# Attention and sorted experts on one core: the last two batches' routing moved in between the first expert slots

## The chip, the core and the metric

The kernel runs on one core of a Trainium2 chip. Such a core has five engines with a queue of instructions each: TensorE (PE, matrix products into the PSUM banks), VectorE (DVE), ScalarE (ACT), GpSimd (POOL) and the sync engine (SP, here a queue of transfers). An engine works through its queue in order and waits at semaphores that other engines raise. The metric is the device time of one execution in microseconds (us), the median of several.

## The reference

Sixteen batches of 512 tokens with 128 features pass one layer: attention on a normalised input, added to the input, then a mixture of eight experts, added again.

```python
x = x + attention(layernorm(x), W)        # softmax over scores with k >= q; zeros masked
x = x + ffn(layernorm(x), ...)
# ffn: one of 4 groups per token (macro), both of its 2 experts weighted (micro)
macro = sigmoid(xf @ macro_w); mv, mi = top_1(macro) / (sum + 1e-9)
micro = sigmoid(einsum('td,gde->tge', xf, micro_w)); uv, ui = top_2(micro) / (sum + 1e-9)
w = macro_full[:, :, None] * micro_full
h = silu(x @ gate_w) * (x @ up_w)         # per expert, 256 wide
out = einsum('te,tef,efd->td', w, h, down_w)
```

So each token goes to one group of two experts, which are 512 wide together.

## The kernel before, in words

**Attention.** A batch is four tiles of 128 tokens. The attention is a pipeline over steps k; in one step every engine works at stages of several batches (batch k's scores, batch k-1's softmax, batch k-2's weighing of values, batch k-3's routing, and so on). The order inside a step is written out by hand in each engine's `step`; `attention_steps` runs k from -3 to 17. On GpSimd a step has `scatter(k-5)`, `deviations2(k-3)` and `residual(k-1)`.

**Routing of a batch n**, in the order of its dependencies: `attend` (TensorE, the last attention product, into `ps_o`), `residual` (GpSimd, two operations: for tokens with every score masked the mean of the values, plus the input), `new_x` (VectorE, four operations, the new row into `row`), `stats2`, `meanvar_2`, `variance2` (VectorE), `deviations2` (GpSimd, a power), `transpose_x2` (TensorE turns the rows into `ps_tr`, bank 0), `copy_x2T` (ScalarE), `logits` (TensorE), `scale_logits` (VectorE), `exp_logits` (ScalarE), a chain of small operations on VectorE that picks the group and the weights, `positions` (TensorE, a prefix count), `place_rows` (VectorE), and `scatter` (GpSimd, four indirect transfers that put the rows, sorted by group, into a scratch tensor `sorted_rows` in memory). There are three buffers for `row`, so `new_x` of batch 15 waits until `scatter` of batch 12 has landed.

**Expert slots.** The sorted rows are worked off in 67 slots of 128 rows of one group. SP loads a slot's rows (`rowin`, eight buffers). GpSimd's `normalise` makes `yn`; TensorE turns it ("turning of the row tile") into `ps_y`, which is bank 0 too; ScalarE copies it, rounded, to `yh`, VectorE takes the rest to `yl`. TensorE then has, in slot s and in this order: the turning of row tile s+1, the gate product G of slot s (three products of 512 columns), the turning of `hid` of slot s-1 (four), the up product U of slot s (three), the down product D of slot s-2 (eight). ScalarE has per slot `yh`, the silu of G (`act_g`) and the rounded copy `hh` of the turned `hid`; VectorE has `yl`, `hl` (what the rounding left), `hid` (two operations) and the output (two). GpSimd sends the output with an indirect transfer. In the text, G(3) is the gate product of slot 3.

The first 37 slots are filled from batches 0 to 9 and their table (`first_table`) is made during the attention; the other slots need the table that follows the last batch (`last_ends` to `last_slots`, VectorE). So the slots can run while the last batches are still being routed. `expert_steps` calls, for the first `TAIL_SLOTS` slots, a function `tail(s)` of each engine behind that engine's work of slot s; there stand the pieces of the routing of batch 15, and the last table.

Around the change the order on TensorE is: the attention's last step (k = 17), `transpose_x2` of batch 15, `positions` of batch 14, the turning of row tile 0, `logits` of batch 15 (`tail(-1)`), slot 0. VectorE and ScalarE have the same work in step 17 and behind it; GpSimd has `normalise` for slots 0 and 1, `deviations2(15)`, `scatter(13)`, three more `normalise`, `scatter(14)`, and then per slot a `normalise`, a send, and in slots 5 to 8 one transfer of `scatter(15)`.

## Time and profile before

| | us |
|---|---|
| time, median of 3 runs | 409.37 (408.24 to 410.43) |
| profiled execution | 411.65 |
| its span, first to last instruction | 409.8 |
| TensorE busy in the span | 373.1 (91%) |
| VectorE, GpSimd, ScalarE busy | 312.7, 251.5, 226.3 |
| mean granted clock of TensorE | 0.956 |

The trace has starts and durations of single instructions, and in brackets how long an engine stood before one and which engine and line ended that. TensorE's products overlap, so a row's duration is longer than the distance to the next row. The granted clock is the part of full speed that TensorE got.

### The profile page before, as it was taken

How to read it: one execution, taken by the hardware profiler on the slowest of the kernel's cores; microseconds unless marked ns; L12 is line 12 of the kernel's file. 1: busy time of each engine (PE TensorE's matmuls, PEld its weight loads, DVE VectorE, ACT ScalarE, POOL GpSimd, SP SyncE). 2: the span in 40 equal slices, each digit the busy share in tenths (PEclk: the TensorE clock that was granted, in tenths of full speed). 3: DMA queues.
4: the chain of work that ended last, by engine and by line, in shares of the span. 5: the costliest groups of instructions: out<-in, count | busy, mean ns of one | idle time of the engine just before them, and what ended most of it. 6: DMA issues, size and time to landing. Idle time of an engine off the chain costs nothing. (4 is left out here: it accounts for less than half of the span.)

```text
span 409.8 us, 9280 instructions
## 1 busy us (share of the span) xinstructions
PE 373.1 (91%) x2315; PEld 294.5 (72%) x2315; DVE 312.7 (76%) x1400; ACT 226.3 (55%) x577; POOL 251.5 (61%) x305
## 2 busy tenths in 40 slices
PE   5679989999999999894999999999999999999980
PEld 4446657777777777673678888888878888888860
DVE  3298999999999988885498877777777777777750
ACT  3358778788887887652544444444445454544420
POOL 5179758888888887775735845454544545454430
PEclk9969999999999999995599999999999999999995
DMA  9902112222223110020101211111121111111100
GB/s 236 314 8 74 48 31 80 85 90 91 81 88 99 59 61 29 29 80 25 48 21 54 68 54 40 56 42 54 53 62 49 53 38 48 45 51 40 39 22 7
DMA packets 36897, 26.14 MB, mean 64 GB/s; under 512 B 4711, under 2 KB 34792, under 8 KB 36848
## 3 DMA queue, kind: packets, MB, share of 16 engines
q1 hardware_dynamic: 31840, 16.69, 15.1%
q0 software_dynamic: 4192, 8.66, 6.0%
q8 instruction: 22, 0.36, 0.4%
q10 hardware_dynamic: 816, 0.20, 0.3%
q14 instruction: 27, 0.22, 0.2%
HBM read 16.40 MB, written 9.33 MB: 63 GB/s over the span
## 5 line engine op out<-in xcount | busy, mean ns | idle before, releaser
L502 POOL DMA_INDIRECT out_dram<-outb,rowin x67 | 68.1, 1016 | 91.0 <-DVE outb L1132 86.9
L1113 DVE TENSOR_TENSOR hl<-bank,hh 128x512 fp32r<-128x512 f32 x67 | 46.3, 691 | 46.9 <-ACT hh L645 46.7
L1376 PE MATMUL bank<-wds,hh 128*128 x268 | 73.0, 324 | 1.1 <-DVE outb L1132 1.1
L433 POOL DMA_INDIRECT sorted_rows<-row,place x64 | 63.1, 986 | 17.4 <-issue 16.1
L1325 PE MATMUL bank<-wguh,yh 128*128 x134 | 65.5, 489 | 0.0
L634 ACT ACTIVATE yh<-bank 128x128 fp32r<-128x128 f32 x67 | 18.6, 278 | 74.8 <-PE bank L1338 74.8
L1121 DVE SCALAR_TENSOR_TENSOR hid<-act_g,rowin,bank 128x256 f32<-128x256 f32 x134 | 57.9, 473 | 2.1 <-PE bank L1327 2.0
L639 ACT ACTIVATE act_g<-bank 128x512 f32<-128x512 f32 x67 | 40.1, 598 | 30.7 <-PE bank L1327 30.7
L1327 PE MATMUL bank<-wguh,yl 128*128 x134 | 54.3, 405 | 0.0
L1376 PEld LDWEIGHTS bank<-wds,hh 128*128 128x128 f32 x268 | 51.0, 190 | 4.2 <-issue 1.2
L1326 PE MATMUL bank<-wgul,yh 128*128 x134 | 54.1, 404 | 0.0
L1177 PE MATMUL bank<-xnT,qT 128*128 128x512 f32 (+3 forms) x128 | 47.1, 452 | 6.6 <-DVE negmax L678 6.2
L1197 PE MATMUL bank<-probsT,xn 128*128 128x512 f32 (+3 forms) x128 | 46.1, 442 | 0.5 <-ACT probsT L551 0.4
L1378 PE MATMUL bank<-wds,hl 128*128 x201 | 45.1, 224 | 0.0
L1355 PE MATMUL bank<-ident,hid 128*128 128x128 f32 x268 | 42.5, 281 | 1.4 <-DVE hid L1121 1.4
L1355 PEld LDWEIGHTS bank<-ident,hid 128*128 128x128 f32 x268 | 29.1, 142 | 19.1 <-issue 16.6
L544 ACT ACTIVATE probs<-negs,negmax 128x512 f32<-128x512 f32 (+1 forms) x64 | 35.7, 557 | 11.7 <-DVE negmax L678 11.5
L645 ACT ACTIVATE hh<-bank 128x512 fp32r<-128x512 f32 x67 | 39.8, 594 | 3.4 <-PE bank L1355 3.3
L1378 PEld LDWEIGHTS bank<-wds,hl 128*128 128x128 f32 x201 | 38.6, 192 | 3.0
L551 ACT ACTIVATE probsT<-bank 128x512 f32<-128x512 f32 (+1 forms) x64 | 27.8, 436 | 19.4 <-PE bank L1189 18.2
L497 POOL TENSOR_SCALAR yn<-rowin 128x128 f32<-128x128 f32 x67 | 29.9, 446 | 6.5 <-DMA rowin<-sorted_rows 2.9
L670 DVE TENSOR_SCALAR zmask<-bank 128x512 f32<-128x512 f32 (+1 forms) x64 | 30.9, 483 | 1.7 <-PE bank L1179 0.9
(163 smaller groups left out, 854.1 us busy)
## 6 DMA issues: line engine op xcount, KB each, us to landing
rowin<-sorted_rows SPq DMA_DIRECT2D x67, 68.0 KB, 1.9
xin<-in_L_attn_x_dram SPq DMA_DIRECT2D x16, 256.0 KB, 2.9
xres<-in_L_attn_x_dram SPq DMA_DIRECT2D x16, 256.0 KB
out_dram<-outb,rowin POOLq DMA_INDIRECT x67, 2.4
wgu<-in_L_ffn_gate_w_dram SPq DMA_DIRECT2D x4, 256.0 KB, 6.2
wgu<-in_L_ffn_up_w_dram SPq DMA_DIRECT2D x4, 256.0 KB, 6.0
wd<-in_L_ffn_down_w_dram SPq DMA_DIRECT2D x4, 256.0 KB, 6.2
sorted_rows<-row,place POOLq DMA_INDIRECT x64
```

Of the source, the lines that this page charges most:

```text
L433: nc.gpsimd.indirect_dma_start(out=scratch, out_offset=bass.IndirectOffsetOnAxis(ap=place[n.buf][:, i:i + 1], axis=0), in_=row[n.buf][:, i ...
L502: nc.gpsimd.indirect_dma_start(out=out_d.rearrange("b s d -> (b s) d"), out_offset=bass.IndirectOffsetOnAxis(ap=rowin[s.buf][:, TOKEN:TOKE ...
L1113: nc.vector.tensor_tensor(hl[n.buf % 2][:, :], ps_ht[:, :], hh[n.buf % 2][:, :].bitcast(F32), ALU.subtract).then_inc(hl_done, 1)
L1121: nc.vector.scalar_tensor_tensor(out=hid[s.buf % 2][:, e * F:(e + 1) * F], in0=act_g[s.buf % 2][:, e * F:(e + 1) * F], scalar=rowin[s.buf] ...
L1177: nc.tensor.matmul(ps_s[i % 2][:, 0:WIDTH[i]], qT[n.buf][:, i * P:(i + 1) * P], xnT[n.buf][:, i * P:S], start=True, stop=False)
L1197: mm = nc.tensor.matmul(ps_z[:, 0:(j + 1) * P], xn[n.buf][:, j, :], probsT[m][:, 0:(j + 1) * P], start=m == 0, stop=m == NT - 1)
L1325: nc.tensor.matmul(out, hi, whi, start=start, stop=False)
L1326: nc.tensor.matmul(out, hi, wlo, start=False, stop=False)
L1327: return nc.tensor.matmul(out, lo, whi, start=False, stop=stop)
L1355: last = nc.tensor.transpose(ps_ht[:, c * P:(c + 1) * P], hid[n.buf % 2][:, c * P:(c + 1) * P], ident[:, :])
L1376: last = nc.tensor.matmul(ps_out[:, 0:2 * D], hi, wdc, start=c == 0, stop=c == NC - 1)
L1378: nc.tensor.matmul(ps_out[:, 0:D], lo, wdc[:, 0, :], start=False, stop=False)
```

## The change

The attention's steps end at k = 16 on four engines and at k = 15 on GpSimd. What step 17 did for batches 13 to 15, and the routing behind it, is written out: TensorE does the attention of batch 15 in `tail(-1)`, directly in front of slot 0, and the turning of row tile 0 comes before `logits(14)`. The routing of batches 14 and 15 goes into `tail(0)` to `tail(13)`, the last table into `tail(14)` to `tail(17)`; `TAIL_SLOTS` becomes 20. `residual` of batch 15 leaves GpSimd; VectorE does it with four operations (`last_residual`). GpSimd scatters batch 13 behind five `normalise`, batch 14 in slots 5 to 8, batch 15 in slots 12 to 15. The banks of G and U change (2 and 4, 3 and 1). The rows of batch 15 are turned in slot 1, once three `yl` are made; the turning of row tile 3 waits for `copy_x2T(15)` and stands behind G(2).

```diff
-    TAIL_SLOTS = 18
+    TAIL_SLOTS = 20
-        ps_y, ps_g, ps_u, ps_ht, ps_out = bank[0], bank[1:3], bank[3:5], bank[5], bank[6]
+        ps_y, ps_g, ps_u = bank[0], (bank[2], bank[4]), (bank[3], bank[1])
+        ps_ht, ps_out = bank[5], bank[6]
...
-        def attention_steps(step):
+        def attention_steps(step, last):
             for k in STEPS:
-                step(Turn(R1, 0, k))
+                if k <= last:
+                    step(Turn(R1, 0, k))
+
+        n11, n12, n13, n14, n15 = (Turn(R1, 0, n) for n in range(B - 5, B))
...
-            for s in range(2):
+            scatter(n11)
+            deviations2(n13)
+            scatter(n12)
+            deviations2(n14)
+            for s in range(AHEAD):
                 normalise(Turn(R2, 0, s))
-            deviations2(Turn(R1, 0, B - 1))
-            scatter(Turn(R1, 0, B - 3))
-            for s in range(2, AHEAD):
-                normalise(Turn(R2, 0, s))
-            scatter(Turn(R1, 0, B - 2))
+            scatter(n13)
             for s in range(3 * R2 - AHEAD):
                 normalise(Turn(R2, 0, s + AHEAD))
                 send(Turn(R2, 0, s))
+                if s == 2:
+                    deviations2(n15)
                 if s == 5:
-                    scatter_ready(Turn(R1, 0, B - 1))
+                    scatter_ready(n14)
                 if 5 <= s < 5 + NT:
-                    scatter_tile(Turn(R1, 0, B - 1), s - 5)
+                    scatter_tile(n14, s - 5)
+                if s == 12:
+                    scatter_ready(n15)
+                if 12 <= s < 12 + NT:
+                    scatter_tile(n15, s - 12)
...
-            attention_steps(step)
-
-            act.wait_ge(consts, N_CONST)
-
-            nc.scalar.activation(silu_first[:, :], ones[:, 0:1], ACT.Silu)
+            attention_steps(step, B)
...
             def tail(s):
+                if s == -1:
+                    exp_logits(n14)
+                    act.wait_ge(consts, N_CONST)
+
+                    nc.scalar.activation(silu_first[:, :], ones[:, 0:1], ACT.Silu)
                 if s == 1:
-                    exp_logits(Turn(R1, 0, B - 1))
-
+                    copy_x2T(n15)
+                if s == 8:
+                    exp_logits(n15)
+
+            copy_zT(n15)
             expert_steps(act, step2, tail)
...
+            def last_residual(n):
+                dve.wait_ge(masked_found, n.count(1, 1))
+                dve.wait_ge(vt_done, n.count(1, 1))
+                dve.wait_ge(x1_step, (n - R1).count(X1, X1))
+                dve.wait_ge(res_in[n.buf], n.round * 16 + 16)
+                for i in range(NT):
+                    nc.vector.scalar_tensor_tensor(out=resid[n.buf][:, i, :], in0=vtot[n.buf][:, :],
+                                                   scalar=u512[n.buf][:, i:i + 1], in1=xres[n.buf][:, i, :],
+                                                   op0=ALU.mult, op1=ALU.add).then_inc(last_resid, 1)
+
             def new_x(n, i):
                 if i == 0:
                     dve.wait_ge(x1_step, n.count(X1, 2))
-                    dve.wait_ge(resid_step, n.count(RES, RES))
+                    if n.off == B - 1:
+                        dve.wait_ge(last_resid, NT)
+                    else:
+                        dve.wait_ge(resid_step, n.count(RES, RES))
...
-            variance2(Turn(R1, 0, B - 1))
-            count_batch(Turn(R1, 0, B - 2))
-            weigh_part(Turn(R1, 0, B - 2), 0)
-            weigh_part(Turn(R1, 0, B - 2), 1)
+            micro_of_pick(n13)
+            position_of_pick(n13)
+            variance2(n14)
+            micro_scores(n13)
...
+            weights(n13)
+            add_count(n13)
+            last_residual(n15)
+            pick_part(n14, 0)
 
             def tail(s):
-                if 0 <= s <= 2:
-                    pick_part(Turn(R1, 0, B - 1), s)
-                if 3 <= s <= 4:
-                    weigh_part(Turn(R1, 0, B - 1), s - 3)
-                if s == 6:
+                if s == -1:
+                    for i in range(NT):
+                        new_x(n15, i)
+                if 0 <= s <= 1:
+                    pick_part(n14, s + 1)
+                if s == 2:
+                    stats2(n15)
+                if s == 3:
+                    meanvar_2(n15)
+                    note_tokens(n15)
+                    variance2(n15)
+                if 4 <= s <= 5:
+                    weigh_part(n14, s - 4)
+                if s == 7:
+                    pick_part(n15, 0)
+                if 9 <= s <= 10:
+                    pick_part(n15, s - 8)
+                if 11 <= s <= 12:
+                    weigh_part(n15, s - 11)
+                if s == 14:
                     last_ends()
...
+                if n.off == B - 1:
+                    pe.wait_ge(yl_done, 3)
                 for i in range(NT):
                     last = nc.tensor.transpose(ps_tr[:, i * P:(i + 1) * P], row[n.buf][:, i, 0:D], ident[:, :])
...
-            transpose_x2(Turn(R1, 0, B - 1))
-            positions(Turn(R1, 0, B - 2))
-
-            pe.wait_ge(wl_done, 2 * G)
-            pe.wait_ge(first_table, FIRST_TABLE)
-            pe.wait_ge(s_masked, B * NT)
-            pe.wait_ge(x2T_done, B)
+            weigh(n15, 0)
+            transpose_probs(n15, 2)
+            weigh(n15, 1)
+            transpose_x2(n14)
+            positions(n13)
+            transpose_probs(n15, 3)
+            weigh(n15, 2)
+            weigh(n15, 3)
+            pe.wait_ge(x2T_done, B - 1)
...
-                if slot_live(s, -1):
-                    n = s + 1
-                    pe.wait_ge(yn_done, n.count(1, 1))
-                    nc.tensor.transpose(ps_y[:, 0:P], yn[n.buf][:, :], ident[:, :]).then_inc(yT_ready, 1)
+                if slot_live(s, -1) and s.off != 2:
+                    transpose_rows(s + 1)
...
+                if s.off == 2:
+                    pe.wait_ge(x2T_done, B)
+                    transpose_rows(s + 1)
...
             def tail(s):
                 if s == -1:
-                    logits(Turn(R1, 0, B - 1))
-                if s == 3:
-                    positions(Turn(R1, 0, B - 1))
-                if s == 5:
+                    logits(n14)
+                    attend(n15)
...
+                if s == 1:
+                    transpose_x2(n15)
+                if s == 4:
+                    positions(n14)
+                if s == 6:
+                    logits(n15)
+                if s == 11:
+                    positions(n15)
+                if s == 13:
                     count_all()
```

On TensorE, from the last weighing products of the attention to the first gate product, the order before is (`xn0` and `probsT`: weighing; `wcent`: `logits`; `wqkv,zT`: `attend`; `row0`: `transpose_x2`; `pick2` and `carry2`: `positions`; `yn0`: row tile 0; `wguh`: G):

```order
L1197 MATMUL bank1<-probsT3,xn0 128x128
L1221 MATMUL bank7<-wcent,x2T 128x12 x4
L1260 MATMUL bank6<-wqkv,zT 128x128 x4
L1209 MATMUL bank0<-ident,row0 128x128 x4
L1164 MATMUL bank7<-pick2,before 128x16
L1165 MATMUL bank7<-carry2,ones 128x16
...
L1338 MATMUL bank0<-ident,yn0 128x128
L1221 MATMUL bank7<-wcent,x2T 128x12 x4
L1321 TENSOR_LOAD slot_group
...
L1338 MATMUL bank0<-ident,yn1 128x128
...
L1325 MATMUL bank1<-wguh,yh0 128x512
```

and in the changed kernel:

```order
L1251 MATMUL bank1<-probsT3,xn0 128x128
L1391 MATMUL bank0<-ident,yn0 128x128
L1277 MATMUL bank7<-wcent,x2T 128x12 x4
L1316 MATMUL bank6<-wqkv,zT 128x128 x4
L1379 TENSOR_LOAD slot_group
...
L1391 MATMUL bank0<-ident,yn1 128x128
...
L1383 MATMUL bank2<-wguh,yh0 128x512
```

The turning of row tile 0 moved in front of `logits(14)` and `attend(15)`; `transpose_x2(15)`, `positions(14)` and the second `logits` are gone from between the attention and G.

On GpSimd, around the scatter of batch 12 (`row0,place0`), the order before is (`halfneg`: `deviations2`; `resid0`: `residual(15)`; `yn0`: `normalise`):

```order
L429 TENSOR_TENSOR row1<-row1,halfneg 128x4
L453 TENSOR_TENSOR resid0<-vtot0,u512_0 128x512
L457 TENSOR_TENSOR resid0<-resid0,xres0 128x512
L433 DMA sorted_rows<-row0,place0 33664x136 x4
L429 TENSOR_TENSOR row2<-row2,halfneg 128x4
L497 TENSOR_SCALAR yn0<-rowin0 128x128
```

and in the changed kernel:

```order
L434 TENSOR_TENSOR row1<-row1,halfneg 128x4
L438 DMA sorted_rows<-row0,place0 33664x136 x4
L434 TENSOR_TENSOR row2<-row2,halfneg 128x4
L502 TENSOR_SCALAR yn0<-rowin0 128x128
L502 TENSOR_SCALAR yn1<-rowin1 128x128
```

The two operations of `residual(15)` are gone; the four transfers stand directly behind `deviations2(13)`.

## Rows read from the trace of the kernel before

**Rows 1.** TensorE's timeline in the slots: start, duration, engine, line, operation, idle before.
```profile
206.85 0.63 PE L1355 MATMUL bank<-ident,hid 128*128 128x128 f32 x4 [0.73 <-DVE hid L1121]
...
208.94 0.18 PE L1164 MATMUL bank<-pick,before 128*128 128x16 f16 x1
...
212.01 0.47 PE L1325 MATMUL bank<-wguh,yh 128*128 x1
...
212.87 0.63 PE L1355 MATMUL bank<-ident,hid 128*128 128x128 f32 x4
...
214.04 0.27 PE L1376 MATMUL bank<-wds,hh 128*128 x1
...
235.61 0.48 PE L1325 MATMUL bank<-wguh,yh 128*128 x1
```

**Rows 2.** Busy time by stretch, all engines: stretch, length, engines, granted clock, transfers.
```profile
172.00:176.00 4.00, 2.45 (x24) 2.06 (x23) 3.98 (x31) 2.50 (x9) 3.27 (x4) 1.00 0.18 64
185.00:186.00 1.00, 0.00 (x0) 0.00 (x0) 0.00 (x0) 0.00 (x0) 0.97 (x2) 1.00 0.50 144
186.00:187.00 1.00, 0.00 (x0) 0.00 (x0) 0.69 (x4) 0.24 (x1) 0.97 (x3) 0.54 0.06 9
195.00:200.00 5.00, 4.16 (x12) 2.77 (x11) 1.34 (x5) 1.25 (x3) 4.25 (x6) 0.50 0.12 42
```

**Rows 3.** TensorE's timeline from the last weighing to G of slot 0.
```profile
182.03 1.02 PE L1197 MATMUL bank<-probsT,xn 128*128 128x256 f32 x4
182.89 0.96 PE L1221 MATMUL bank<-wcent,x2T 128*128 128x12 f32 x8
183.74 1.16 PE L1260 MATMUL bank<-wqkv,zT 128*128 128x128 f32 x8
189.17 1.11 PE L1209 MATMUL bank<-ident,row 128*128 128x128 f32 x4 [4.27 <-DVE row L749]
...
194.08 0.79 PE L1325 MATMUL bank<-wguh,yh 128*128 x1
```

**Rows 4.** GpSimd's timeline in the same stretch.
```profile
178.72 1.27 POOL L457 TENSOR_TENSOR resid<-resid,xres 128x512 f32<-128x512 f32 x1
180.16 1.06 POOL L433 DMA_INDIRECT sorted_rows<-row,place  x1 [0.17 <-issue]
...
185.04 1.05 POOL L429 TENSOR_TENSOR row<-row,halfneg 128x4 f32<-128x4 f32 x1
186.10 0.88 POOL L497 TENSOR_SCALAR yn<-rowin 128x128 f32<-128x128 f32 x2
```

**Rows 5.** VectorE's timeline in the same stretch.
```profile
176.87 0.16 DVE L843 TENSOR_TENSOR row<-msel,wtop 128x8 f32<-128x8 f32 x1
...
182.23 0.23 DVE L769 TENSOR_SCALAR row<-row 128x4 f32<-128x4 f32 x1
...
186.18 0.21 DVE L777 TENSOR_TENSOR slog<-bank,row 128x48 f32<-128x48 f32 x1 [2.84 <-POOL row L429]
...
187.72 0.61 DVE L749 SCALAR_TENSOR_TENSOR row<-bank,rlive,resid 128x128 f32<-128x128 f32 x2 [0.69 <-DMA sorted_rows<-row,place]
```

**Rows 6.** ScalarE's timeline: the exponential's two table loads, and a full slot.
```profile
201.10 1.28 ACT L561 ACT_TABLE_LOAD   x1
...
204.11 0.60 ACT L639 ACTIVATE act_g<-bank 128x512 f32<-128x512 f32 x1
...
225.42 0.59 ACT L645 ACTIVATE hh<-bank 128x512 fp32r<-128x512 f32 x1
...
227.81 0.60 ACT L639 ACTIVATE act_g<-bank 128x512 f32<-128x512 f32 x1 [0.44 <-PE bank L1327]
```

**Rows 7.** The sync engine's timeline: loads of the first eight slots' rows.
```profile
175.87 8.46 SPq L356 DMA_DIRECT2D rowin<-sorted_rows  x8
```

**Rows 8.** VectorE's busy time over the four operations `pick_part(15, 1)`.
```profile
202.67:203.71 1.04, 0.94 (x6) 0.77 0.22 71
```

**Rows 9.** VectorE's timeline in a slot without a routing piece.
```profile
217.16 0.69 DVE L1113 TENSOR_TENSOR hl<-bank,hh 128x512 fp32r<-128x512 f32 x1 [0.80 <-ACT hh L645]
```

More of the change, by code:

```diff
@@ L248, in preln_attention_moe_kernel @@
         resid_step = sem("resid_step")
+        last_resid = sem("last_resid")
         x1_step = sem("x1_step")
@@ L488, in lower_weights @@
                                         ALU.subtract).then_inc(wl_done, 1)
-            attention_steps(step)
+            attention_steps(step, B - 1)
             def normalise(s):
@@ L620, in step @@
                     copy_probsT(k - 1, 3)
-            attention_steps(step)
-            act.wait_ge(consts, N_CONST)
-            nc.scalar.activation(silu_first[:, :], ones[:, 0:1], ACT.Silu)
+            attention_steps(step, B)
             def step2(s):
@@ L1007, in first_part @@
                                                    in1=rowsum1[:, :], op0=ALU.mult, op1=ALU.add).then_inc(first_table, 1)
-            attention_steps(step)
+            attention_steps(step, B)
             def after(done):
@@ L1302, in step @@
                     transpose_probs(k - 1, 1)
-            attention_steps(step)
+            attention_steps(step, B)
             def count_all():
@@ L1329, in _, with transpose_rows @@
             loaded = {}
+            def transpose_rows(n):
+                pe.wait_ge(yn_done, n.count(1, 1))
+                nc.tensor.transpose(ps_y[:, 0:P], yn[n.buf][:, :], ident[:, :]).then_inc(yT_ready, 1)
             def step2(s):
@@ L1382, in tail @@
                 if s == -1:
-                    logits(Turn(R1, 0, B - 1))
-                if s == 3:
-                    positions(Turn(R1, 0, B - 1))
-                if s == 5:
+                    logits(n14)
+                    attend(n15)
+                    pe.wait_ge(wl_done, 2 * G)
+                    pe.wait_ge(first_table, FIRST_TABLE)
+                    pe.wait_ge(s_masked, B * NT)
+                if s == 1:
[7 more added lines that the diff above has]
+                if s == 13:
                     count_all()
```

13 lines of the change are left out of this document (10 added, 3 removed).

## Prediction

> **What bounds the kernel now.** I read the busy shares by stretch first, then TensorE's timeline from the last attention product to the first slot, then the engine that each wait names, last the regular slots.
>
> The reader is to see three things. (1) In the slots TensorE is the bound: a slot lasts (235.61 - 212.01) / 8 = 2.95 us, G 0.86, the turning of hid and U together 1.17, D about 0.95 [rows 1], and there is no idle entry. What the start loses is therefore not given back later: the run ends as much sooner as the slots start sooner. (2) Between attention and slots TensorE stands: nothing done in 185 to 187, where the granted clock goes from 1.00 to 0.54, and 0.50, the level of 1.2 GHz, still in 195 to 200 [rows 2]. The last attention product ends at 183.74 + 1.16 = 184.90; then come 4.27 us idle until new_x of batch 15, and G of slot 0 starts at 194.08 [rows 3]. (3) The chain behind it runs over GpSimd. residual(15) ends at 178.72 + 1.27 = 179.99, only then come the four scatters of batch 12, 180.16 to 185.04, then deviations2(14) until 186.09 [rows 4]; VectorE's scale_logits(14) waits 2.84 us for that, and new_x(15) another 0.69 for the landing of those scatters [rows 5].
>
> **The change, part by part.** The profiled execution is 411.65 us long, its span 409.8; the median is 409.37. I sum against the profiled one and take off the difference of 2.28 at the end.
>
> The start. Without residual(15) on GpSimd, scatter(12) can start when weights(12) are there, 176.87 + 0.16 = 177.03, so at 177.1 instead of 180.16. Four take 180.16 to 185.04 = 4.9 [rows 4], so they end at 182.0. deviations2(14) then needs variance2(14), which ends at 182.23 + 0.23 = 182.46 [rows 5]: 182.5 to 183.55. normalise(0), 0.44 (two take 0.88 [rows 4]), ends at 184.0. TensorE's last weighing product ends at 182.03 + 1.02 = 183.05 [rows 3], and the turning of row tile 0 now stands next in its queue: a new wait of 1.0 us for GpSimd, with logits(14) and the last attention product queued behind it. They take 182.89 to 183.74 = 0.85 and 1.16 [rows 3], so the attention ends at 186.1, 1.2 later than before. In that time ScalarE copies yh(0) and VectorE makes yl(0) behind scale_logits(14), at about 185.7. G of slot 0 starts at 186.2 instead of 194.08: 7.9 sooner. What is late next after new_x is thus normalise(0), and behind it yl(0).
>
> The four operations of last_residual are new on VectorE, and the trace has none like them. The nearest rows are new_x, 0.61 for two [rows 5]; four are 1.1 us, from 183.5 to 184.6, while VectorE would wait for logits(14) until 185.0 (before, it stood 2.84 there). I take 0. At the worst they are not covered at all, 1.1; a gain there is excluded, as VectorE had none of this work.
>
> Slots 0 to 4. Before, from G(0) to G(5): 212.01 - 194.08 = 17.9. After, step by step, with the full-clock durations of [rows 1]:
> Slot 0 has G and U alone, 1.6. ScalarE has its exponential and a table load of 1.28 (as in [rows 6]) in front of yh(1), so yl(1) comes at 187.9, about when U(0) ends (187.8). The slot's group number is read behind that wait and no longer under other work. No row shows that alone: the SP queue takes 8.46 / 8 = 1.06 for a reading and a transfer's issue together [rows 7], an upper end; the lower is 0, and I take 0.3. G(1) at 188.2.
> Slot 1: G, then hid(0), which waits for the silu of the first G and ends at 189.0; turning, U until 190.4, the turning of x2(15) 0.4 (hidden, since yl(2) is late anyway): yl(2) stands on VectorE behind hid(0) and the piece of four routing operations, 202.67 to 203.71 = 1.0 us [rows 8], so it comes at 190.3, plus 0.3 to 0.6 for the second exposed reading and the turning: G(2) at 191.2.
> Slot 2: a second new wait, row tile 3 behind the copy of x2T(15). Behind it in TensorE's queue stand the turning of hid(1), U and D, and ScalarE's yh(3) waits for it. The copy starts when ScalarE is free, about 191.0, and ends under G(2) (until 192.0), so I take 0; uncovered it is the copy's time, 0.6 (the same size as the silu of [rows 6]), as the other end. hid(1) costs 0.4: it is late by the delayed yl(2). G(3) at 194.5.
> Slots 3 and 4: 2.95 each, plus 0.15 each for hid, plus 0.2 for positions(14) (its first product shows 0.18 [rows 1]): G(5) at 200.9; with rounding I take 201.2.
> That is 10.8 before 212.01.
>
> After slot 5. logits(15) in slot 6, 0.85, has TensorE to itself: cost 0.85. positions(15) 0.2. The exponential of batch 15 now falls in slot 8, when the slots are full. From the first table load to the next silu it takes 201.10 to 204.11 = 3.01 us. In a full slot ScalarE has 225.42 + 0.59 to 227.81 = 1.80 free there [rows 6], so silu is 1.2 late, and hh, hl, hid and the turning after it too; that ring has no slack (hl waits 0.80 for hh, so VectorE has that much free [rows 9], but ScalarE's part of the ring starts when its input is there). I take 1.2; before, the same excursion cost TensorE 0.73 in a slot that was not full [rows 1], the low end, and 1.2 + 0.8 is the high end. The routing pieces: VectorE's free 0.80 per slot [rows 9] holds all but the 1.0 of the four-operation piece: 0.3 with rounding for batch 15, and stats2, four row statistics of new_x's width, about at the bound: 0. Sum after slot 5: +2.55, of which before has none.
>
> The Trainium skill, page "ScalarE: Activation LUTs", section "What ACT_TABLE_LOAD costs", speaks against this move: every switch costs, beside the load of about 1283 ns, a drain of about 1380 ns. The rows agree with the load alone: the exponential starts right at the end of the 1.28 us load, and both loads with an exponential and a copy fit in 3.01. By the page the excursion would be longer by an estimated 2.8 us and the time 403.9 (an estimate from that page); by the row it stays 401.1.
>
> The banks of G and U are permuted and every product keeps size and partner: 0 either way. GpSimd's sends: scatter(14) and (15) now run between two groups of four sends, as scatter(15) alone did; normalise runs five slots ahead, which hides a lag of a microsecond. deviations2(15), 1.05, stands before normalise(8), but its reader is slot 7. Cost 0; without that lead, 1 us each.
>
> Sum: -10.8 + 0.85 + 0.2 + 1.2 + 0.3 = -8.25, and I take -8.3. Profiled 403.3; the median 409.37 - 8.3 = 401.1.
>
> **The rivals.**
> B, the first slots run with no waits at all and the excursion hides: five slots cost 3 x 2.95 + 1.6 + 2.4 + 0.2 = 13.05 instead of 15.0, and the excursion and the piece nothing: -8.3 - 1.95 - 1.5 = -11.7, so 397.7. For it: the walk counts every latency once. Against it: yl(1) and yl(2) stand behind named work.
> C, VectorE becomes the bound: eleven routing pieces in slots 0 to 12 stand in front of yl and hl. Most have four to six operations and no reciprocal; from the 1.0 of the four-operation piece [rows 8] I estimate 0.75 on average. If only 0.4 of the free 0.80 serves (yh or hh come at the wrong moment), the excess is 11 x 0.35 = 3.9, of which 0.3 is in the sum: -8.3 + 3.6 = -4.7, so 404.7. For it: VectorE's 0.80 of slack [rows 9] is an entry of one slot without a piece. Against: before, table pieces of the same kind stood in slots 6 to 9 without an idle entry on TensorE.
> D, the early start doesn't come: scatter(12) still ends at 185, normalise(0) at 186.5, and two steps of TensorE's work are now queued behind it. G(0) at 188.7, 2.5 later than in the forecast, and 3.5 us of standing bring back the low clock, and with it the first five slots as before, 17.9 instead of 15.0: -8.3 + 2.5 + 2.9 = -2.9, so 406.5. Against: scatter(12)'s four conditions are all met at 177.1.
> E, slower: TensorE's clock falls in the short waits before and in slots 0 to 2 and stays at 1.2 GHz while pieces hold the slots up. G's first product shows 0.79 at the low level [rows 3] against 0.47 [rows 1], so a slot of 2.95 costs 2.0 to 2.9 more, say 2.5; from 3.3 slots on this eats the whole gain, and at six slots the time is 401.1 + 15 = 416. For it: before, the clock fell in the second microsecond after the attention [rows 2]. Against: nothing at all followed there, while in 172 to 176 TensorE worked only 2.45 of 4 us, at 1.00 [rows 2]; here the longest wait is 1.0.
> The Trainium skill, "TensorE: Matmul & The Clock Gate", section "A second HAM failure mode: psum-queue depth-cycling", states E's rule: short pauses between groups of products can make the clock swing between its levels. No stretch here shows it with pauses under 1 us.
>
> **How the numbers follow.** Forecast 0.55 (its own range 399.0 to 403.5), B 0.12, C 0.20, D 0.08, E 0.05. The range 398.5 to 405.2 leaves out half of B, the later part of C, D and E. A measurement tells about 0.5% from no change, 2.05 us: under 407.3 is faster. The forecast, B, C and half of D lie there, 0.91; same 0.05; slower 0.04.
>
> **What would show it.** In the profile after: TensorE's wait for yn before the last attention product about 1 us; no 4-us wait for new_x; G(0) near 186 and G(5) near 201; a granted clock of 1.00 from 180 on; one wait for hid of about 1 us behind the exponential's table loads, in slot 9 or 10; otherwise slots of 2.95. A clock of 0.5 after 184, scatter(12) later than 178, or slots of over 3.2 with VectorE never idle would make it wrong.

## The result and the profile after

Four executions of the changed kernel took 403.32 to 405.01 us, median 404.12; beside them the kernel before took 408.85. The ratio is 0.9879, 95% interval 0.9838 to 0.992: the change makes the kernel faster by 0.8 to 1.6%. A repeat with more executions gave 403.53 against 409.7, ratio 0.9852 (0.9837 to 0.9867), 6.2 us less between the medians. The forecast was 401.1: the sign and the range (398.5 to 405.2) hold, but it lies 3.0 us under the first median and 2.4 under the repeat's; the forecast's own range (399.0 to 403.5) ends where the repeat lies and leaves the first median out.

The profiled execution took 403.37 (span 401.5, mean granted clock 0.975). TensorE's timeline from the last weighing to slot 0, answering [rows 3]: start, duration, engine, line, operation, idle before. The last four lines, from later slots, are G(5), the turning of hid(9), G(11) and G(18).

```profile
182.17 0.49 PE L1251 MATMUL bank<-probsT,xn 128*128 128x128 f32 x2
184.36 0.30 PE L1391 MATMUL bank<-ident,yn 128*128 128x128 f32 x1 [1.70 <-POOL yn L502]
184.50 1.02 PE L1277 MATMUL bank<-wcent,x2T 128*128 128x12 f32 x8
185.37 1.14 PE L1316 MATMUL bank<-wqkv,zT 128*128 128x128 f32 x8
186.97 0.47 PE L1391 MATMUL bank<-ident,yn 128*128 128x128 f32 x1 [0.46 <-issue]
187.09 0.79 PE L1383 MATMUL bank<-wguh,yh 128*128 x1
...
202.46 0.48 PE L1383 MATMUL bank<-wguh,yh 128*128 x1
...
219.89 0.63 PE L1418 MATMUL bank<-ident,hid 128*128 128x128 f32 x4 [1.05 <-DVE hid L1175]
...
222.35 0.49 PE L1383 MATMUL bank<-wguh,yh 128*128 x1
...
243.20 0.49 PE L1383 MATMUL bank<-wguh,yh 128*128 x1
```

The 4.27 us in front of the turning of batch 15's rows are gone. In their place TensorE waits 1.70 for `yn` of row tile 0, with `logits(14)` and the attention product queued behind it, and 0.46 more with nothing to wait for ("issue") between the attention product and row tile 1. The new wait for `hid`, 1.05, is that behind the table loads.

GpSimd's timeline in the same stretch, answering [rows 4]:

```profile
177.76 1.03 POOL L438 DMA_INDIRECT sorted_rows<-row,place  x1 [1.23 <-issue]
...
182.59 1.06 POOL L434 TENSOR_TENSOR row<-row,halfneg 128x4 f32<-128x4 f32 x1
183.65 2.52 POOL L502 TENSOR_SCALAR yn<-rowin 128x128 f32<-128x128 f32 x5
```

The scatter of batch 12 starts at 177.76 instead of 180.16 and deviations2(14) follows at 182.59. VectorE's timeline, answering [rows 5]:

```profile
183.34 1.66 DVE L763 SCALAR_TENSOR_TENSOR resid<-vtot,u,xres 128x128 f32<-128x128 f32 x4
185.55 0.21 DVE L805 TENSOR_TENSOR slog<-bank,row 128x48 f32<-128x48 f32 x1 [0.56 <-PE bank L1277]
185.68 0.28 DVE L1162 TENSOR_TENSOR yl<-bank,yh 128x128 fp32r<-128x128 f32 x1
```

The four operations of last_residual end at 185.0, and VectorE still stands 0.56 for `logits(14)`: they are covered. G(0) starts 1.13 us behind the end of yl(0) (185.68 + 0.28 to 187.09): something other than yl held it. Half of that is the attention product, which runs until 186.51; then come the 0.46 in which TensorE stands.

Busy time by stretch, answering [rows 2] (stretch, length, PE, PEld, DVE, ACT, POOL, granted clock, transfers):

```profile
186.00:188.00 2.00, 1.54 (x8) 1.26 (x7) 1.29 (x5) 1.72 (x4) 1.51 (x3) 0.72 0.03 11
188.00:190.00 2.00, 2.00 (x7) 1.43 (x6) 0.07 (x1) 0.60 (x1) 1.63 (x2) 0.50 0.23 67
192.00:200.00 8.00, 7.76 (x48) 6.12 (x46) 7.03 (x24) 3.95 (x9) 1.46 (x2) 1.00 0.01 4
```

The clock fell all the same, to the level of 1.2 GHz, from 186.9 to 190.3 by the trace's record of the clock, which is 3.4 us (in the kernel before 17.1, from 186.1 to 203.2), and was then back at 1.00 through the slots.

ScalarE's timeline around the exponential of batch 15, answering [rows 6]:

```profile
214.14 1.28 ACT L572 ACT_TABLE_LOAD   x1
215.44 0.24 ACT L572 ACTIVATE elog<-slog 128x48 f32<-128x48 f32 x1
215.59 0.26 ACT L641 ACTIVATE yh<-bank 128x128 fp32r<-128x128 f32 x1
215.86 1.28 ACT L646 ACT_TABLE_LOAD   x1
217.16 0.60 ACT L646 ACTIVATE act_g<-bank 128x512 f32<-128x512 f32 x1
```

From the first load to the silu it is 3.02 us, as before.

### The profile page after: what moved, and what is told of

Read it like the earlier page. It is cut to its first block and busy times, and to the rows that moved or that the text cites. A ratio compares the mean times of both kernels' runs of the same rounds, so it can differ in the third digit from the quotient of the medians.

```text
span 401.5 us, 9284 instructions
## 1 busy us (share of the span) xinstructions
PE 368.4 (92%) x2315; PEld 291.2 (73%) x2315; DVE 313.7 (78%) x1404; ACT 226.1 (56%) x577; POOL 248.8 (62%) x303
## 5 line engine op out<-in xcount | busy, mean ns | idle before, releaser
L1439 PE MATMUL bank<-wds,hh 128*128 x268 | 72.1, 321 | 1.1 <-DVE outb L1186 1.1
L1231 PE MATMUL bank<-xnT,qT 128*128 128x512 f32 (+3 forms) x128 | 46.1, 444 | 6.6 <-DVE negmax L693 6.1
```

The lines of the kernel that those rows point to most:

```text
L1231: nc.tensor.matmul(ps_s[i % 2][:, 0:WIDTH[i]], qT[n.buf][:, i * P:(i + 1) * P], xnT[n.buf][:, i * P:S], start=True, stop=False)
L1439: last = nc.tensor.matmul(ps_out[:, 0:2 * D], hi, wdc, start=c == 0, stop=c == NC - 1)
```

## The experiments

Each ratio is against the kernel before, run on the same chip. The runs are spread over three chips, on which the kernel before took 409.70, 409.56 and 409.28; so differences of a few tenths between medians of different chips say nothing. Two runs without an edit came first, to see what an ordinary execution of each kernel looks like.

**The kernel before again.**

> The kernel before, unchanged. Between the two profiles shown the gain is 8.3 us, between the medians 4.7. Theory: single executions of one kernel differ by how long TensorE's clock stays at 1.2 GHz in the gap before the slots and at the ends (before: 408.2 to 411.7), so the profile of before was a long one. Expected here: median 408.5 to 409.5, and in the new profile a distance from the last attention product (183.7) to G(5) that is 1 to 3 us shorter than the 28.3 of the first, with a shorter stretch at the low clock. Rival: the executions differ in the attention or the late slots (loads of rows), then the distance to G(5) is 28.3 again within 0.3.

Measured 409.76 against 409.7, ratio 1.0006 (0.9988 to 1.0023). TensorE's timeline: attention product, `transpose_x2(15)`, `positions(14)`, `logits(15)`, G(0), G(5), G(18).

```profile
183.56 1.16 PE L1260 MATMUL bank<-wqkv,zT 128*128 128x128 f32 x8
188.19 1.11 PE L1209 MATMUL bank<-ident,row 128*128 128x128 f32 x4 [3.47 <-DVE row L749]
190.10 0.17 PE L1164 MATMUL bank<-pick,before 128*128 128x16 f16 x1 [0.80 <-DVE carry L701]
...
191.30 1.85 PE L1221 MATMUL bank<-wcent,x2T 128*128 128x12 f32 x8 [0.52 <-DVE posm L658]
...
193.25 0.79 PE L1325 MATMUL bank<-wguh,yh 128*128 x1
...
211.02 0.48 PE L1325 MATMUL bank<-wguh,yh 128*128 x1
...
249.29 0.48 PE L1325 MATMUL bank<-wguh,yh 128*128 x1
```

The wait for new_x is 3.47 here and 4.27 in [rows 3]; G(0) comes 0.83 sooner. From the attention product to G(5) it is 27.46 us instead of 28.27, so 0.8 shorter, a little under what the theory asked for. The span is 407.7 instead of 409.8: besides the 0.83, about 0.2 of that lies in slots 0 to 4, 0.4 at slot 36 and 0.8 behind the last gate product. The execution on which the prediction summed was thus a long one, and 0.83 of its excess lies at exactly the place that the change removes.

**The changed kernel again.**

> The changed kernel, unchanged. Theory: as in the first profile, last attention product to G(5) 17.1 us (185.4 to 202.5), the low clock for about 3.5 us around G(0); the time 403.3 to 405.0 with two groups 1.6 us apart, which differ in the length of the low clock at the start of the slots. Rival: the two groups differ elsewhere (slot 36, the attention's first steps), with the distance to G(5) unchanged.

Measured 403.53 (402.92 to 403.74), ratio 0.9852 (0.9837 to 0.9867). The same rows in its timeline:

```profile
183.99 0.30 PE L1391 MATMUL bank<-ident,yn 128*128 128x128 f32 x1 [1.71 <-POOL yn L502]
...
185.15 1.14 PE L1316 MATMUL bank<-wqkv,zT 128*128 128x128 f32 x8
...
186.87 0.63 PE L1383 MATMUL bank<-wguh,yh 128*128 x1
...
202.22 0.47 PE L1383 MATMUL bank<-wguh,yh 128*128 x1
...
242.87 0.49 PE L1383 MATMUL bank<-wguh,yh 128*128 x1
```

There are no two groups of times, but the distance from the attention product to G(5) is 17.07, as the theory had it. Between these two profiles, G(0) is 6.38 sooner, G(5) 8.80, G(18) 6.42, and the span 6.6 shorter. This pair is the base of what follows.

**Row tile 0 behind logits(14).** The turning of row tile 0 goes between `logits(14)` and the attention product, last_residual behind yl(0).

```diff
-            last_residual(n15)
...
                 if s == -1:
+                    last_residual(n15)
...
-                if slot_live(s, -1) and s.off != 2:
+                if slot_live(s, -1) and s.off not in (-1, 2):
...
                     logits(n14)
+                    transpose_rows(n0)
                     attend(n15)
```

> The changed kernel with two moves: on TensorE the turning of row tile 0 stands between logits(14) and the last attention product instead of ahead of both, and on VectorE last_residual stands behind yl(0) instead of ahead of it. Theory (the new waits in front of G(0) are 1.70 us for yn(0) and 0.46 for the group number): logits(14) fills the wait, yl(0) comes at about 185.0 under the attention product, G(0) at about 185.6 instead of 187.1, and with under 1 us of standing the clock stays at 2.4 GHz: 1.5 + 1 = 2 to 3 us faster than the changed kernel, 401 to 402. Rival: hid(0), the table load and the routing pieces set the pace of slots 0 to 3 anyway, then G(5) stays and the time is that of the changed kernel within 0.5.

Measured 402.46 (401.53 to 404.04), ratio 0.9819 (0.9803 to 0.9835): 1.07 less than the repeat, on the same chip. That is about half of what the theory had; the clock was to stay at 2.4 GHz, and it fell for 3.4 us as before. The profiled execution is the longest of the five, 404.04.

```profile
184.27 0.33 PE L1392 MATMUL bank<-ident,yn 128*128 128x128 f32 x1 [0.72 <-POOL yn L502]
184.43 1.07 PE L1316 MATMUL bank<-wqkv,zT 128*128 128x128 f32 x8
186.39 0.32 PE L1392 MATMUL bank<-ident,yn 128*128 128x128 f32 x1 [0.90 <-POOL yn L502]
186.52 0.50 PE L1383 MATMUL bank<-wguh,yh 128*128 x1
```

The wait for yn falls from 1.71 to 0.72 because logits(14) now lies in it, but G(0) gains only 0.35: 0.90 opens behind the attention product. It is put down to yn, but the five yn were made from 183.77 on within 2.30, so yn(1) was there at about 184.7, and yl(0) ended at 185.23; what else stands there in TensorE's queue is the reading of the group number, behind the wait for yl(0). GpSimd's timeline in the same run shows a wait at slot 37 for the slot's rows, and SP's timeline what stands in front of that load:

```profile
296.04 0.44 POOL L502 TENSOR_SCALAR yn<-rowin 128x128 f32<-128x128 f32 x1 [4.16 <-DMA rowin<-sorted_rows]
```
```profile
286.30 4.11 SPq L378 DMA_DIRECT2D sorted_rows<-padrow  x4
```

SP writes four tiles of padding rows between the row loads of slot 36 and slot 37, and issues the load of slot 37 only when they have landed. So that load is late in every kernel with this block, in the kernel before too (normalise waits 2.54 in the run of it above). In the repeat the same wait is 2.34, and G(36) comes only 0.1 late:

```profile
294.96 0.44 POOL L502 TENSOR_SCALAR yn<-rowin 128x128 f32<-128x128 f32 x1 [2.34 <-DMA rowin<-sorted_rows]
```

Here it is 4.16, and G(36) comes 1.9 us late in this execution, because the row load itself took 3.57 from issue to landing, where the repeat's took 1.86.

**The group number ahead of the wait for yl.**

```diff
-                    pe.wait_ge(yl_done, s.count(1, 1))
                     g = loaded[isinstance(s.trip, int), s.off] = group_of(s)
+                    pe.wait_ge(yl_done, s.count(1, 1))
```

> The changed kernel with the reading of a slot's group number ahead of the wait for yl instead of behind it. In the profiles the turning of row tile 1 starts 1.0 us after yl(0) is done and that of slot 2's G 0.9 after yl(2), with 0.46 and 0.24 to 0.5 of it shown as waits for nothing else. Theory: the reading is what stands there, and ahead of the wait it is hidden: G(0) 0.5 and G(3) about 0.8 to 1.2 us earlier, 402.3 to 403.0 against 403.5. Rival: it is the handing over of yl, then nothing changes.

Measured 405.0 (404.36 to 406.9), ratio 0.9891 (0.9868 to 0.9913): slower than the repeat by 1.5, where 0.5 to 1.2 less was expected. Yet the edit did what it should at its place:

```profile
186.53 1.14 PE L1316 MATMUL bank<-wqkv,zT 128*128 128x128 f32 x8
...
187.53 0.54 PE L1383 MATMUL bank<-wguh,yh 128*128 x1
```

G(0) starts 1.00 behind the start of the attention product instead of 1.72 (186.87 - 185.15). The loss is elsewhere. The attention product itself comes 1.38 later, as the stretch 58 to 62, in the middle of the attention, ran near the low clock (here 0.57; 1.00 in the repeat):

```profile
58.00:62.00 4.00, 4.00 (x18) 3.05 (x18) 2.50 (x20) 2.84 (x10) 3.15 (x4) 0.57 0.01 3
```

But little of that is left later: G(0) is 0.66 behind the repeat, G(35) 0.18. The rest, 2.1 of the 2.2 us by which this execution's span is longer, comes at slot 36: normalise waited 4.32 us for the rows of slot 37, as the last padding took 3.56 from issue to landing (1.58 in the repeat). Whether the other executions of this kernel lost it at the same place isn't shown. Why the clock fell at 58 is not settled: a later run shows the same fall in one execution of another kernel.

**residual(15) back on GpSimd.**

```diff
             deviations2(n13)
+            residual(n15)
             scatter(n12)
...
+                    dve.wait_ge(resid_step, n.count(RES, RES))
...
-            last_residual(n15)
```

> The changed kernel with residual(15) back on GpSimd, two operations between deviations2(13) and scatter(12), and without last_residual on VectorE. Theory: scatter(12), deviations2(14) and normalise(0) come 2.3 to 2.5 us later, the turning of row tile 0, logits(14) and the last attention product stand behind them in TensorE's queue, and new_x(15) waits again for the landing of scatter(12): G(0) near 189.3, the time 2 to 3.5 us above the changed kernel, 405.5 to 407. So about a third to a half of the gain of 6.2 hangs on that move. Rival: the gain comes from the order on TensorE and the pieces in the slots alone, then 403.5 to 404.

Measured 406.23 (405.68 to 407.32), ratio 0.992 (0.9901 to 0.9938): 2.7 slower than the repeat. GpSimd's timeline shows why, in the first transfer of scatter(12):

```profile
179.84 1.06 POOL L438 DMA_INDIRECT sorted_rows<-row,place  x1 [0.16 <-issue]
```

The scatter is back at 179.84, TensorE's wait for yn(0) grows to 3.58, G(0) moves to 190.10 (+3.23), as the theory had it. So 2.7 of the 6.2 us belong to this one operation's place.

**TensorE kept busy, before and after.** Products whose output nobody reads fill TensorE's waits. In the kernel before: 16 behind the last attention product, 2 ahead of positions(14), 10 behind U(0). In the changed kernel: 7 in the wait for yn(0), 3 behind the attention product.

```diff
+            busy(7)
             pe.wait_ge(x2T_done, B - 1)
...
                     attend(n15)
+                    busy(3)
```

> The kernel before, with 28 products of no use on TensorE (into a free bank): 16 behind the last attention product, 2 ahead of positions(14), 10 behind U of slot 0. They keep TensorE working where it stood, and change no result. Theory: the low clock alone is the smaller part of the gain, since VectorE's and GpSimd's chain (scatter, new_x, deviations2, normalise(2) at 197.8) stands in the gap whatever the clock does: 1 to 2.5 us faster than before, 406.5 to 408. Rival: the gain of the change is mostly the clock, then this gives 4 us or more, 405 or less.

> The changed kernel with 10 products of no use on TensorE: 7 in the wait of 1.7 us for yn(0), 3 behind the last attention product. In the two profiles of the changed kernel the clock falls to 1.2 GHz at about 186.6 and is back at about 190. Theory A: that low stretch costs, since G and U of slot 0 take 2.75 us instead of 1.6 and hid(0) follows U(0): with the clock held up G(1) comes 1 us earlier and G(5) too, 402 to 403 against 403.5. Theory B: as in the kernel before, where keeping TensorE at work moved nothing (410.2 against 409.7), yl and the routing pieces on VectorE set the pace: the same within 0.5, 403 to 404.

Measured in the kernel before: 410.21, ratio 1.0009 (0.9995 to 1.0023), no gain, where theory and rival both had one. Its stretches:

```profile
190.00:192.00 2.00, 1.10 (x12) 0.94 (x12) 1.83 (x18) 1.28 (x3) 1.43 (x2) 1.00 0.00 0
192.00:200.00 8.00, 7.51 (x35) 6.79 (x35) 1.49 (x6) 0.93 (x3) 6.57 (x9) 0.57 0.13 44
```

The clock was held to 192.1 (187.6 without the products), and G(0) still came at 193.24 (193.25 without): there the chain over GpSimd and VectorE sets the gap, and the low clock in it costs nothing. Behind G(0) the run says nothing. The clock was at 0.5 from 192.1 to 199.0, and the 10 products behind U(0) ran 3.84 us in it, in front of G(1), which came 2.7 later than without them (G(5) 1.6 later). What the low clock costs in the first slots of the kernel before is therefore not shown.

In the changed kernel: 403.42 (402.98 to 406.44), ratio 0.9869 (0.9838 to 0.9899), no gain that the times can tell. But the profile has the clock at 1.00 where the repeat has 0.64, in this order:

```profile
186.00:190.00 4.00, 3.96 (x25) 2.96 (x23) 2.70 (x9) 2.69 (x6) 3.09 (x4) 1.00 0.11 35
```
```profile
186.00:190.00 4.00, 3.54 (x12) 2.64 (x11) 1.59 (x6) 2.21 (x5) 3.09 (x4) 0.64 0.11 35
```

Slots 0 to 4 took 14.15 (186.84 to 200.99) instead of 15.35. Of these 1.2 us 1.05 held to slot 35, and they were lost to one wait on GpSimd:

```profile
295.32 0.44 POOL L502 TENSOR_SCALAR yn<-rowin 128x128 f32<-128x128 f32 x1 [3.76 <-DMA rowin<-sorted_rows]
```

It isn't the early slots that lengthen this wait, for the paddings move with the slots: they follow slot 36's load, and start at 285.93 here against 286.95 in the repeat. (In the run without an exponential, further down, the slots come a little earlier still, and the wait is 2.42.) What is longer is the last padding's way to memory. Transfers from 289 to 293 here, and from 290 to 294 in the repeat (the letter q with a number is a queue; the last number of a padding line is the time from issue to landing):

```profile
q8 instruction: 1, 0.02, 1.9%
...
sorted_rows<-padrow SPq DMA_DIRECT2D x1, 68.0 KB, 3.1
```
```profile
sorted_rows<-padrow SPq DMA_DIRECT2D x1, 68.0 KB, 1.6
```

In that time a transfer of the program's own instructions, 16 KB on queue 8, ran here for 1.20 us, and none in the repeat. The same stands beside the late landings of the two runs above, for 1.21 and 0.88 us. The last section has the count over all traces.

**The paddings earlier, without and with the useless products.** SP writes one padding ahead of each of four row loads, slots 28 to 31, instead of all four ahead of slot 37's.

```diff
             for g in range(G):
                 ...
                 sp.dma_start(scratch[bass.ds(at, P), :], padrow[:, :]).then_inc(padded, 16)
+                load_rows(Turn(R2, 0, 3 * R2 + 4 + g))
...
```

> The changed kernel with one thing moved on SP: the four transfers of padding rows stand between the row loads of slots 28 to 31, and no longer in one piece ahead of the loads of slots 37 and later. Theory: where the slots come earlier, normalise of a slot near 37 waits for its rows, because SP issues that load only behind the four paddings and their landing; this wait (0.1 us longer than usual in the repeat of the changed kernel, 1.4, 1.9 and 2.2 us in three other runs) goes. Then no interval between two slots from 34 to 40 is over 3.4 us, and the time is 402.9 (402.0 to 403.4) against 403.5 of the repeat. Rival: the load waits for the scattered rows themselves or for a row buffer that is not free; then one interval there stays at 4 us or more, and the time stays at 403.5 or above.

> The changed kernel with the useless products of the earlier run (7 in the wait for yn(0), 3 behind the last attention product) and with the paddings moved as in the run beside it. Theory: the stretch at the low clock costs 1.2 us at the slots, and it did not show in the time because the wait for rows at slot 36 gave it back; with that wait gone it reaches the end: G(5) at 201.0, G(60) 1.0 to 1.3 ahead of the run beside it, and 1.0 to 1.3 us less time than that run, 401.8. Rival: the low clock costs nothing in the end because another wait, for the scattered rows or the last landing, takes its place: the same time as the run beside it within 0.4.

Measured: the paddings alone 403.28 (402.72 to 404.87), ratio 0.9856 (0.9825 to 0.9887), which can't be told from the repeat; with the useless products 401.81 (401.73 to 405.17), ratio 0.982 (0.9791 to 0.9849), 1.47 less; the two intervals overlap, but six of the seven executions are no longer than the shortest with the paddings alone. In both, normalise has no wait for rows around slot 37 any more: it starts right behind a send, slot by slot.

The profiles agree: slots 0 to 4 take 15.24 and 14.18, and from G(0) to the end it is 213.96 and 212.95, so 1.0 less. The low clock behind the attention thus costs 1.0 to 1.2 us by the profiles, and the wait for rows had hidden that. The profiled execution of the second kernel happens to be its longest, 405.17, with the clock low early in the attention, as in the run of the group number:

```profile
58.00:62.00 4.00, 4.00 (x15) 3.14 (x16) 2.60 (x20) 2.86 (x10) 3.15 (x4) 0.50 0.02 7
```

Four of the seven executions lie at 401.73 to 401.81. This is the shortest median of all kernels here.

**No exponential for batch 15.** A scaled copy (by 0) stands for it, so ScalarE loads no table in the slots; this leaves that batch's routing scores out of the computation.

```diff
-                    exp_logits(n15)
+                    act.wait_ge(log_scaled, n15.count(1, 1))
+                    act.wait_ge(picked, n14.count(PICK, 1))
+                    nc.scalar.activation(elog[:, :, :], slog[:, :, :], ACT.Copy, scale=0.0).then_inc(exp_done, 1)
```

> The changed kernel with the exponential of batch 15's routing in slot 8 replaced by a copy with scale 0, which leaves that batch's routing scores out (all its tokens go to one group) and needs no table load. Theory: the two table loads cost 1.5 us at slot 11 (G(11) stands 4.45 behind G(10) in place of 2.93), as silu, hh, hl and hid follow them in a ring without slack: slot 11 at 2.9 to 3.0, 1.3 to 1.6 us faster than the changed kernel, 402.0 against 403.5. Rival: the ring catches up in the next slots or another piece stands there instead, then less than 0.5. By the page of the Trainium skill that adds a drain to each load, "ScalarE: Activation LUTs", section "What ACT_TABLE_LOAD costs", the gain would be some 2.8 us more (an estimate from that page).

Measured 402.78 (402.25 to 405.23), ratio 0.9844 (0.9819 to 0.9868), 0.75 under the repeat, which can't be told from nothing, as the intervals overlap. In the profile the turning of hid(9) has lost its wait, and the interval from G(10) to G(11) is 3.34 instead of 4.39:

```profile
218.31 0.63 PE L1420 MATMUL bank<-ident,hid 128*128 128x128 f32 x4
```

The loads cost 1.05 at the slots, less than the 1.3 to 1.6 of the theory; the remaining 0.4 over a usual slot (2.92) has another cause, which was not looked for. The 1.1 us are still there at the last gate product (382.00 against 383.13); behind it this execution loses 0.9, its clock having fallen at 388.3, ahead of the last down product, and not at 391.9, behind it.

**The exponential on GpSimd, with the other edits.** Row tile 0 behind logits(14), the paddings earlier, and the exponential as a power of 1/e on GpSimd; the second kernel also reads the group number first.

```diff
...
+                    nc.gpsimd.tensor_tensor(elog[:, :, :], inve[:, :, :], slog[:, :, :], ALU.pow).then_inc(exp_done, 1)
...
```

> The changed kernel with three edits: the turning of slot 0 ahead of the last attention product (and the last residual behind yl(0)), the exponential of the last batch on GpSimd as a power of 1/e, so that ScalarE loads no table in the slots, and the paddings moved. Theory: the prices add up: 1.07 by the run of the first edit, 0.8 to 1.05 by the run without the exponential, 0.3 to 1.0 by the paddings; 403.5 less 2.2 to 3.1 is 400.4 to 401.3, and the longest interval between two slots up to 17 is that of logits(15), 3.8 us. Rival: the power on GpSimd takes over 1 us of the engine that normalises rows, and a slot near 7 then waits for yn: 401.8 to 402.5.

> The kernel beside it with a fourth edit: TensorE's queue reads the number of a slot's expert group ahead of its wait for yl, and not behind it. Theory: about 1.0 us of that reading lies open at slot 0 and about 0.2 in each of the next ones; with it ahead of the wait, G(0) follows turning(1) without the gap of 0.46 and comes 0.8 to 1.0 earlier, and the time is 399.6 to 400.5, 0.8 less than the run beside it. Rival: in the run of this edit alone TensorE fell to the low clock at 58 us, in the attention, and was 1.4 us slower; if the edit itself brings that about, the rows of 58 to 62 us are doubled here too, and the time is 401.5 to 402.5.

Measured 409.63 (407.81 to 411.13), ratio 1.0013 (0.9988 to 1.0037), and 408.55, ratio 0.9988 (0.9963 to 1.0014): 7 to 9 us over what theory and rival gave for the first, 6 to 9 for the second. GpSimd's and TensorE's timelines of the first of them:

```profile
212.98 8.05 POOL L534 TENSOR_TENSOR elog<-inve,slog 128x48 f32<-128x48 f32 x1
```
```profile
222.83 0.47 PE L1398 MATMUL bank<-ident,yn 128*128 128x128 f32 x1 [6.91 <-POOL yn L507]
```

A power of 48 elements a partition takes 8.05 us where deviations2, 4 elements, takes 1.06; the five-slot lead of normalise does not cover that, and TensorE stands 6.91. Up to there the edits added up: G(9) was 1.85 and 2.56 ahead of the repeat. Reading the group number first brought G(0) from 186.18 to 185.23, 0.95 as expected, and the clock from 58 to 62 was 1.00, so that edit by itself does not bring the fall there about. The two medians' intervals overlap, so the times say nothing on it.

## Why the prediction was right, and where its size was off

**The mechanism held.** The order of events is as forecast: scatter, deviations2, normalise, a new wait for yn ahead of logits(14) and the attention product, no wait for new_x. residual(15)'s place carries 2.7 us (shown by putting it back). last_residual costs nothing: mis-sized (1.66 for four, taken 1.1), but covered with 0.56 to spare.

The other 3.5 us are read from the timelines; no run takes them apart. Of the 6.38 by which G(0) is sooner in the pair, 0.61 are a sooner end of the weighing, 2.62 are shorter waits behind it (1.71 and 0.46 instead of 3.47, 0.80 and 0.52), and the other 3.15 are the time of work that no longer stands in front of G(0): `transpose_x2(15)`, `positions(14)` and the second `logits`. Slots 0 to 4 take 15.35 instead of 17.77, with 3.4 us at the low clock instead of 13.7; how much of these 2.4 is the clock stays open.

**G(0): 6.4 sooner, not 7.9.** Of the 1.5, 0.83 is the execution summed on (194.08 against 193.25): its wait for new_x was 4.27, an ordinary one's 3.47. The text set the profiled time 2.28 over the median and then took the same difference off both sides; what should have been asked is where the 2.28 lie. The other 0.67 lie behind the turning of row tile 0, which came at 183.99 in the repeat, where the sum has 184.0. (The wait for yn(0) was 1.71 and not 1.0, but as the weighing ended sooner, at 182.27 and not 183.05, this cost nothing there. In the first profile the turning came 0.36 late: weights(12) had ended at 176.98, as summed, but the first transfer of the scatter follows 0.78 later, and its "issue" entry names no releaser.) Of the 0.67, 0.19 are `logits(14)` and the attention product. The other 0.48 are the step that the sum left out: it has G(0) 0.1 behind the attention product, and there are 0.58, as the group number of slot 0 is read there. The sum has a price for such a reading only from G(1) on, 0.3; reading it first gained 0.72 at G(0) in one pair of kernels and 0.95 in the other, near the upper of the prediction's two bounds, 0 and 1.06 [rows 7].

**Slots 0 to 4: 15.35, not 15.0.** The clock was to be 1.00 from 180 on, and was not: this step of the forecast failed, and a clock of 0.5 after 184 was one of its own signs of being wrong. It fell to the level of 1.2 GHz after the 1.70 and 0.46 us of standing and stayed there to about 190. The price is 1.2 at the slots (15.35 to 14.15 with the clock held) and 1.0 at the end. With the clock held the slots take less than the 15.0 of the sum, so its waits, with 0.3 of rounding, were put too high by 0.85, and the two errors cancel but for 0.35. The Trainium skill, "TensorE: Matmul & The Clock Gate", "A second HAM failure mode: psum-queue depth-cycling", has short pauses between groups of products as a cause of a clock that swings; these rows agree in the direction, with pauses of 1.70 and 0.46, though the clock here fell once and came back once. But a kernel with pauses of 0.71, 0.89 and 0.42 there kept 1.00 (the exponential on GpSimd) while one with 0.72 and 0.90 did not (row tile 0 behind logits(14)): the rows give no rule for when.

**After slot 5: +2.55 summed, +2.54 measured** (202.46 to 243.20 is 40.74; in the execution before, 212.01 to 250.21 is 38.20), and +2.38 in the repeat (40.65 against 38.27). Inside it logits(15) is 0.87 (summed 0.85), and the interval of the table loads 1.5 (summed 1.2), of which 1.05 are the loads by experiment; positions and pieces are 0.2, summed 0.5, so that the sum is met to 0.01 is in part luck. The load, which starts 0.02 behind the copy before it (213.52 + 0.60 to 214.14) and is followed at once by the exponential (214.14 + 1.28 to 215.44), leaves no place for the drain of some 1380 ns in the Trainium skill, "ScalarE: Activation LUTs", "What ACT_TABLE_LOAD costs": the weighing of page against row was right.

**Does a sooner start last to the end?** Here it did, to 0.2 us from G(18) on (6.42 at G(18), 6.6 in the span), but the sentence "is not given back later" was too strong. The load of slot 37 stands behind SP's paddings with nearly no room: one late landing there took 1.4 to 2.1 us from three profiled executions, and from two of them all that they had gained over the repeat by slot 35.

**Luck.** The sum gave 403.3 for the profiled execution, and 403.37 was measured. That is chance: of the 8.28 us between the two profiled executions 1.27 lie behind G(18), at slot 36 and behind the last gate product, where the sum has nothing, and they make up for what is too large in it ahead of G(18).

**The rivals.** B (397.7): the first slots have waits and the excursion does not hide; false. C (404.7): near the first median, but for another reason; TensorE's waits name no yl and no routing piece in the slots, and the slots are 2.92; false. D: the early start came, false, though the low clock that it spoke of came too. E: the clock fell, but for 3.4 us and not for several slots; its price was 1.0 to 1.2, not 15.

## What to carry to other kernels

Before a gain is summed on one execution, ask where that execution differs from the median; if the difference lies in the wait to be removed, it goes with it and isn't a gain. Look at how much room a load has that stands behind a block of other transfers: here four paddings left none, a late landing hid the worth of another edit, and spreading the paddings showed it. Useless products that keep the clock up stand in the queue like any others, so they belong only where the engine waits. A scalar read on the critical queue belongs ahead of the wait that it does not depend on.

## What the runs showed of the hardware that was not expected

GpSimd's power takes 1.06 us for 4 elements a partition and 8.05 for 48; if its cost is linear, which two sizes do not show, that is an estimated 0.16 us for each more. TensorE at half clock cost nothing in front of G(0) in the kernel before, where others set the end, and 1.0 to 1.2 us behind the attention product in the changed one. The clock also fell in the middle of the attention, at 58 us, in two profiled executions of kernels whose text there is the same as in those where it did not; the cause stays open.

Loading of the program's own instructions goes with late landings. Between 260 and 380 us the fourteen traces here have 537 transfers that SP issued and whose landing is recorded, all of 68 KB. Of the 371 with no instruction transfer (16 KB on queue 8 or 8 KB on queue 14) between issue and landing, every one landed within 2.00 us; of the 166 with one, 70 took over 2.2, up to 3.9. That the one delays the other is what these counts suggest; no run here changes the code loading alone.
